# Table rows named by the blank slots of a four-layer graph network

## The diff under test

Two iota instructions on GpSimd write the index field of the blank rows: lane p, tile t of a group names row 24p + 3t instead of row 0. The start of the fill of the slot array waits for them as well (six counts in place of four).

```diff
+PAD_STEP = NODES // (P * GT)
...
             for o, (w, k) in enumerate(((A_W, A_KEY), (B_W, B_KEY))):
                 pool.memset(blank[o].rearrange("p (t c) -> p t c", t=GT)[:, :, k:k + 1], -1.0).then_inc(s_blank, 1)
+            for o, k in enumerate((A_IDX, B_IDX)):
+
+                pool.iota(blank[o].rearrange("p (t c) -> p t c", t=GT)[:, :, k].bitcast(I32), pattern=[[PAD_STEP, GT]], base=0,
+                          channel_multiplier=PAD_STEP * GT).then_inc(s_blank, 1)
...
-            act.wait_ge(s_blank, 4)
+            act.wait_ge(s_blank, 6)
```

## The program it belongs to

```python
s, v = s @ W_nl0, einsum('nmi,mk->nki', v, W_nl1)      # the table: one row of 160 per node
w = relu(edge_feature @ W_fc1) @ W_fc2
xs, xv = s[dst], v[dst]                                # gather, one row per edge
tp = concatenate([w0 * xs, ...], axis=-1)
agg = segment_sum(tp, src, num_segments=N) / DENOM     # sum over the edges of a node
```

## Baseline

| | before |
|---|---|
| median of 3 runs | 6326.96 us (6325.39 to 6328.03) |
| profiled execution, its own time | 6318.5 us |
| span of the profiled execution | 6316.5 us |
| POOL (GpSimd) busy | 4217.4 us, 67% |
| PE (TensorE) busy | 4116.9 us, 65% |
| DVE (VectorE) busy | 3529.7 us, 56% |
| ACT (ScalarE) busy | 3434.8 us, 54% |
| indirect gathers on POOL | 3520, mean 954 ns, 3356.7 us busy |
| chain that ended last, largest parts | POOL 29%, issue 19%, DMA 13%, PE 11% |
| mean granted TensorE clock | 0.894 |

### Profiler output for the unedited kernel

One profiled execution on the slowest core, in us unless ns is written; L12 is line 12 of the kernel. 1 busy time (PEld: TensorE's weight loads), 2 busy tenths in 40 slices (PEclk: granted clock), 3 DMA queues, 4 the chain that ended last, 5 costly groups with the idle time before them and its releaser, 6 DMA issues.

```text
span 6316.5 us, 109949 instructions
## 1 busy us (share of the span) xinstructions
PE 4116.9 (65%) x22628; PEld 3645.2 (58%) x22628; DVE 3529.7 (56%) x10802; ACT 3434.8 (54%) x14704; POOL 4217.4 (67%) x4426
## 2 busy tenths in 40 slices
PE   0000011129999998799999986454545588888887
PEld 0000001129988887688888875444444577777776
DVE  8899400038877776466666655233233356666666
ACT  0000000016666664488888876666666467777773
POOL 2355777767777775177777764777777457777772
PEclk9999999999999999899999997555555699999998
DMA  8321223324444446022222252222222422222234
GB/s 314 109 44 45 71 75 80 77 61 94 94 91 93 92 92 70 27 79 78 79 78 78 79 68 56 79 79 78 79 79 79 43 64 79 78 78 79 79 76 38
DMA packets 660093, 506.69 MB, mean 80 GB/s; under 512 B 445302, under 2 KB 563333, under 8 KB 659894
## 3 DMA queue, kind: packets, MB, share of 16 engines
q0 software_dynamic: 195888, 316.94, 21.5%
q1 hardware_dynamic: 381782, 148.41, 9.7%
q10 hardware_dynamic: 82352, 40.52, 2.2%
HBM read 423.69 MB, written 96.48 MB: 82 GB/s over the span
## 4 chain that ended last, share of the span: by engine, by line
POOL 29%; issue 19%; DMA 13%; PE 11%; DVE 4%; DVEq 1%; SPq 1%; ACT 1%; POOLq 1%; ACTq 0%
POOL gath L739 29%; DMA gath<-table,rows 9%; PE bank L1557 2%; DMA rows<-rows_b 2%; PE bank L1507 2%; PE bank L1484 2%; PE bank L1549 1%; DVE work L1213 1%; DMA rows<-rows_a 1%; PE bank L1509 1%; PE bank L1503 1%; DVE acc L1197 1%; DVE work L1209 1%; DVEq L1220 0%; PE bank L1457 0%
## 5 line engine op out<-in xcount | busy, mean ns | idle before, releaser
L739 POOL DMA_INDIRECT gath<-table,rows x3520 | 3356.7, 954 | 1223.3 <-issue 1004.0
L866 ACT ACTIVATE sel<-acc,rows 128x32 f32<-128x32 f32 x10560 | 2294.1, 307 | 713.0 <-DVE acc L1188 712.2
L1197 DVE TENSOR_TENSOR acc<-acc,bank 128x160 f32 (+1 forms) x3520 | 1208.3, 343 | 1068.7 <-PE bank L1503 704.4
L1507 PE MATMUL bank<-work,sel 128*128 128x160 f32 (+1 forms) x5280 | 1341.5, 336 | 95.9 <-DVE acc L1197 94.7
L1484 PE MATMUL bank<-w,work 128*128 128x224 f32 (+2 forms) x5280 | 1169.0, 344 | 114.3 <-DVE work L1213 104.2
L1509 PE MATMUL bank<-work,sel 128*128 128x160 f32 x5280 | 1156.6, 301 | 0.0
L670 POOL DMA_INDIRECT rows_a<-acc x782 | 770.2, 985 | 528.7 <-ACT acc L800 291.0
L1484 PEld LDWEIGHTS bank<-w,work 128*128 128x128 f32 (+1 forms) x5280 | 894.5, 192 | 261.5 <-DVE work L1213 192.5
L1507 PEld LDWEIGHTS bank<-work,sel 128*128 128x128 f32 x5280 | 886.7, 191 | 193.4 <-DVE acc L1197 167.7
L1209 DVE TENSOR_TENSOR work<-bank,gath 128x256 f32<-128x256 f32 x1320 | 555.7, 421 | 775.2 <-DMA gath<-table,rows 715.6
L1509 PEld LDWEIGHTS bank<-work,sel 128*128 128x128 f32 x5280 | 915.9, 192 | 46.3
(11 more groups left out here) (216 smaller groups left out, 2961.0 us busy)
## 6 DMA issues: line engine op xcount, KB each, us to landing
gath<-table,rows POOLq DMA_INDIRECT x3520
rows<-rows_b SPq DMA_DIRECT2D x330, 128.0 KB
rows_a<-acc ACTq DMA_DIRECT2D x1, 30360.0 KB, 111.5
rows<-rows_a SPq DMA_DIRECT2D x110, 256.0 KB
acc<-in_rows_a SPq DMA_DIRECT2D x34, 793.5 KB, 4.5
acc<-in_rows_b SPq DMA_DIRECT2D x34, 368.0 KB, 3.5
rows_given<-acc SPq DMA_DIRECT2D x34, 368.0 KB, 3.9
rows_a<-acc POOLq DMA_INDIRECT x782
```

Source lines behind the costliest of these rows:

```text
L739: pool.indirect_dma_start(gath[q][:, u, :], None, table_dram[n][:, :], bass.IndirectOffsetOnAxis(ap=flat[:, u * w + first:u * w + first + ...
L866: i = act.activation(sel[q][:, t, at:at + BIN], hot, ACT.Copy, scale=e[:, k:k + 1])
L1197: dve.tensor_tensor(sums, sums, bank(6 + b, P, 256 * h, 256 * h + L.width), ALU.add).then_inc(S["fl"].sem, 1)
L1507: pe.matmul(out, sel[qv][:, t, 96:224], work[:, a + NF:a + NF + L.width], start=True, stop=False, skip_group_check=True)
```

## Forecast, written ahead of the run

GpSimd's gather pace, 1.25 us a tile, was taken to bound most of each layer, with blank tiles slower at layer ends. Four layers times 23 us (14 stalls, about 9 late landing) is 92; 6327 - 92 = 6235 us, range 6205 to 6275.

## Measured

The kernel now needs 1.5% less time.

With the blank slots spread over the table the kernel takes 6230.19 us, the median of 6 runs (6229.19 to 6233.38), against 6327.49 us for the kernel before in the same comparison (6 runs). The ratio is 0.9846, 95% interval 0.9834 to 0.9859: 97 us less.

A forecast was written before the change was run, and what follows sets the result against it.

The forecast's parts named there:

- the blank tiles would run at GpSimd's pace with distinct rows: Whole blank tiles at each layer's end: distinct rows would bring them to GpSimd's 1.25 us a tile.
- blank lanes in part-filled tiles cost nothing: Part-filled tiles: their blank lanes cost nothing before the change, since GpSimd's pace hides them.
- The two added iotas: Two small iotas before a 111.5 us fill, while the first scatter waits for something else: at most 1 us.
- the number of gathers in the blank stretch: End of layer four, about 6145 to 6228 us: engines at eight or nine tenths, number of gathers called the same.
- The sum, 23 us in each of four layers: Each layer's end: 83 us taken against about 60 at GpSimd's pace, so 23 us lost per layer.
- 14 in stalls: GpSimd's 6.08 and 8.63 us waits for edge rows in layer four, less 0.30 us each: 14 us a layer.
- a late landing: Last blank gathers of a layer land late and the rest of the layer waits: about 9 us a layer.
- 65 from the waits in all four layers: Waits of 49.0, 48.3 and 8.9 us, less 0.3 each of 84 and the first load's 15.7: 65 us.
- The price of layer four: The 23 us read from layer four's end, multiplied by four to cover all layers.
- the 92 us: Whole kernel: four layers times 23 us, the total saving taken off 6327 us.
- The way to no gain: Blank tiles' reads: rows 15,360 bytes apart collide like one row, stalls stay, 6328 us; chance within 0.2% 0.05.
- The smaller risk: The lower granted clock's stretch may move to other work when layers end earlier, either way; no size given.

## Looking back

### Why the prediction was right

The prediction was 6235 us, with a range of 6205 to 6275; measured were 6230.2 against 6327.5 us, a ratio of 0.9846.

The cause, as the runs show it: gathers in flight whose reads nearly all fall on one row of the table are served at about 1.84 us per gather of 128 reads, while GpSimd can issue one every 1.25 us. Naming row 0 in all filled slots of layer one, with the blank slots left spread, took the kernel from 6230 to 6721 us, with 864 gathers in 1590 us and the DMA engines 0.77 busy. Before the change this happened to the whole blank tiles at the end of each layer, about 46 by an estimate from layer four. The DMA engines fell behind, edge rows could not be loaded until the gathers of two groups before had landed, and GpSimd stood: between two stalls at the end of layer four it took 28.7 us for 16 gathers, 1.79 us each.

That the blank tiles would run at GpSimd's pace with distinct rows held: 46 gathers in 59 us at the end of layer four, where 47 took 83. That blank lanes in part-filled tiles cost nothing fits as well: mid-layer, 637 gathers came in 800 us after the change and 638 before. The two added iotas, put at 1 us at most, show no cost: the first gather starts at 1359.7 us, and at 1359.6 before. One reading of the prediction was loose: it took the number of gathers in the blank stretch to be the same as elsewhere, and fewer were issued there in the same time (47 in 83 us, against 638 in 800 us mid-layer).

The sum, 23 us in each of four layers, 14 in stalls and 9 in a late landing, was near. By the profiles the span became 88.6 us shorter: layer one gave 30.2 us and the others 18.2, 20.0 and 20.2. Idle time before gathers gave 63.6 us of it. The prediction had 14 a layer, 56, and beside it 65 from the waits in all four layers, which it called agreement; the 65 was the better figure. The late landing of a layer's last gathers was put at 9 us a layer and was worth 6 to 8: the first memset of the next layer waits 16.65 us in place of 24.02 after layer one. The price of layer four was taken for every layer, and that put layer one too low and the others a little too high: before, POOL had six waits of 0.8 to 9.1 us at the end of layer one, some 20 us, in place of 14. Layer one also loads larger edge rows than the others; that this makes its stalls longer was not tested. So the 92 us came near the 88.6 us of the profiles in part because the two errors offset each other. With the spread rows in the last three layers only the kernel took 6263.8 us, and each later layer began 31 us later than with the whole change: the layers' gains add up.

The profiles' 88.6 us and the runs' 97 us differ because the profiled execution of before, 6318.5 us, was quicker than the runs of before that were compared (6323.1 to 6332.9).

The way to no gain, that rows at a regular distance collide as one row does, did not come about. With rows 640 bytes apart the kernel took 6232.0 us, as good as with the 15,360 bytes of the change (6230.2 us). The Trainium skill, "DMA: Bandwidth & Descriptors", section "Latency and other measured facts", has copies slowing at row pitches of 2 MiB and more, and infers, unverified, that the streams meet on one memory channel; no run here has such a pitch. A pitch of zero is what this kernel had, and it is slow: 1.84 us a gather.

Not in the prediction: what counts is how few rows are read by all gathers in flight, not whether the lanes of one gather share a row. With one row per tile, a different one for each tile of a group, the last 80 gathers of layer one took 101.7 us, against 119.5 before and 100.2 after the change, although each gather there still read a single row. With two rows in every blank gather of layer one they took 100.2 us. And the row's place does not matter much: with row 1536 in place of row 0 in all blank slots the stalls stayed and the kernel took 6337.7 us.

The smaller risk, that the stretch at the lower granted clock moves to other work, did not show. Layer three ran at a granted clock of 0.50 in both kernels and gained 20.0 us, as the others did.

### What to carry to other kernels

Padding that is multiplied by zero still has to be read. Where gathers fill unused lanes with one default index, give the lanes different valid indices; here both sets of 128 distinct rows that were tried did, and two rows in the first layer with four in the others gave nearly all (a ratio of 0.9858 in place of 0.9846). The sign in a profile is a stretch where the DMA share rises (0.28 to 0.83) while the bytes per second fall (78 to 56 GB/s) and no more gathers are issued. A gather's cost at the issuing engine does not show it: GpSimd's instruction took 0.95 us either way.

### What the runs showed of the hardware

A gather of 128 reads, nearly all of one 640-byte row, takes 1.84 us when others like it are in flight, which is 14 ns a read. The core's 16 DMA engines count as busy meanwhile (0.77 on the mean), so a high DMA share is no sign of bytes moved (64 GB/s).

TensorE's clock fell with the stalls. In the blank stretch of layer four the mean granted clock was 0.79 before, part of it at the lower level of 1.2 GHz, with TensorE busy 62.6 of 83 us. After, it was 1.00 (2.4 GHz), with 51.8 of 59 us busy. When all of layer one was slowed, its filled slots naming one row, it was 0.86, with 1194 of 1590 us busy. No cost of it could be told apart: the layer that ran at 0.50 in both kernels gained as much as the others.

GpSimd's pace differed a little between the profiles of three kernels: 715, 716 and 718 gathers in 900 us of layer two, away from its end, where they differ only in the row that some blank lanes name. Whether the kernel or the execution makes the difference was not tested. At 3,520 gathers it is worth up to some 18 us, estimated from those counts, and a single run cannot settle a difference of that size.
